# Working the feed-forward tiles of a query block inside the attention units of the next block

### What is the reference?

```python
x_norm = _layernorm(x, gamma, beta)
q, k = x_norm @ w_q, x_norm @ w_k      # per head, then l2-normalized
v = x @ w_v
align = jnp.einsum('bhqd,bhkd->bhqk', q, k)
resonance = 0.5 + 0.5 * jnp.tanh((align - 0.27) * 15.0)
modulation = resonance * gate_q[..., :, None] * gate_k[..., None, :]
fused = jnp.einsum('bhqk,bhkd->bhqd', modulation, v)
x = _layernorm(x + fused @ w_o + b_o)
# feed-forward; fp4_linear rounds both operands to a grid of 8 values, by blocks of 16
h = jax.nn.silu(fp4_linear(x, w_gate)) * fp4_linear(x, w_up)     # 704 wide
x = _layernorm(x + fp4_linear(h, w_down))
```

### What was edited?

The head groups are now innermost: unit (j, g) is query block j, head group g. The keys, values and queries of a unit are loaded for each unit, double buffered. Once the four units of block j-1 are done, its four tiles of 128 tokens go through the output projection and the feed-forward part, one tile for each unit of block j, cut into pieces that TensorE works at fixed groups of the unit (BEGIN and END name the group after which a piece comes; END pieces belong to the tile begun one unit earlier). The pieces use PSUM bank 6. The score groups are 4 and 2 banks (44 of them), and the sigmoids are kept in a longer ring. The gate's silu is made of a sigmoid on ScalarE and two multiplies on VectorE; the rounding to the grid and the layer norms of these tiles are on VectorE. The transposes of the feed-forward weights are placed in unit (0, 2). The last four tiles keep the old third stage.

```diff
-GROUPS = [4, 3, 3, 3, 4, 3, 3, 3, 3, 3] * 4
+GROUPS = [4, 2] * 20 + [2, 2, 2, 2]
 BANK = (0, 4)
+C_BANK = 6
 SUM_BANK = 7
 NGRP = len(GROUPS)
 FIRST = [sum(GROUPS[:g]) for g in range(NGRP)]
-SBUFS = 4
-assert sum(GROUPS) == KT * HG and NGRP % SBUFS == 0 and min(GROUPS) == 3
-def quads_with(g):
-    end = FIRST[g] + GROUPS[g]
-    return range(FIRST[g] // HG, end // HG)
+CYC = 6
+RES_CYCS = 4
+assert sum(GROUPS) == KT * HG and NGRP % 4 == 0
+NIN = 2 * 2 * len(PAIRS) + 1
+def sums_at(g):
+    at = {0: [], 40: [29], 42: [30], 43: [31]}
+    for c in range(10):
+        if c:
+            at[4 * c] = [3 * c - 1, 3 * c]
+        at[4 * c + 2] = [0, 1] if c == 0 else [3 * c + 1]
+    return at.get(g, [])
+assert sorted(k for g in range(NGRP) for k in sums_at(g)) == list(range(KT))
+FH = F // 2
+BEGIN = {7: "P", 19: "X", 23: "G0", 27: "G1", 31: "G2", 35: "G3"}
+END = {0: "H0", 3: "H1", 11: "D0", 15: "D1"}
+GATE_ACT = {25: 0, 29: 1}
+PREP = {3 + 4 * i: i for i in range(9)}
+NTAIL = HG
...
+        def units(fori, unit, before=lambda r: None):
+            for j in range(LOOP_FROM):
+                for g in range(HG):
+                    unit(j, g)
+            with fori(LOOP_FROM, NUNIT // HG) as j:
+                before(j - LOOP_FROM)
+                for g in range(HG):
+                    unit(j, g)
+        def begins(j, g):
+            return not isinstance(j, int) or j >= 1
+        def ends(j, g):
+            return not isinstance(j, int) or HG * j + g > HG
...
+            def load_unit(j, g, par):
+                b, i = j // QB, j % QB
+                for m, (pk, pq) in enumerate(PAIRS):
                     for hh in range(2):
                         o = hh * HROWS + m * HD
-                        sp.dma_start(ks[o:o + HD, :, c * tk:(c + 1) * tk],
-                                     kd[b, pk, bass.ds(g * HG * HD, HG * HD), c * tk:(c + 1) * tk]
-                                     .rearrange("(w e d) t -> e d w t", w=2, e=2)[hh]).then_inc(b_k[c], 16)
-                sp.dma_start(vt[:, c * vw:(c + 1) * vw],
-                             vd[b, g, :, c * CHUNK:(c + 1) * CHUNK, :].rearrange("p k e -> p (k e)"))\
-                  .then_inc(b_v[c], 16)
-            for r in range(NR):
-                sp.wait_ge(a_out[r], 16 * (NBLK - 1))
-            sp.wait_ge(a_outv, 16 * NG * NBLK)
-            sp.wait_ge(a_lo, NBLK)
-            for c in range(NCH):
-                load_chunk(0, c)
+                        rows = slice(g * HG * HD, (g + 1) * HG * HD)
+                        sp.dma_start(ks[o:o + HD, par],
+                                     kd[b, pk, rows, :].rearrange("(w e d) t -> e d w t", w=2, e=2)[hh])\
+                          .then_inc(b_in[par], 16)
+                        sp.dma_start(qs[o:o + HD, par],
+                                     qd[b, pq, rows, bass.ds(i * BLK, BLK)]
+                                     .rearrange("(w e d) t -> e d w t", w=2, e=2)[hh]).then_inc(b_in[par], 16)
+                sp.dma_start(vt[:, par, 0:KT * HG * HD], vd[b, g].rearrange("p k e -> p (k e)"))\
+                  .then_inc(b_in[par], 16)
...
+            def unit(j, g):
+                u, par = HG * j + g, g % 2
+                b, i = j // QB, j % QB
+                sp.wait_ge(b_ev, u + 1)
+                sp.sem_inc(sp_pass, 1)
+                first = isinstance(u, int) and u == 0
+                if not first:
+                    store_sums(j if g else j - 1, (g - 1) % HG)
+                for h in range(HG):
+                    sp.dma_start(gqb[32 * h:32 * h + 32, :],
+                                 gqd[b, g * HG + h:g * HG + h + 1, bass.ds(i * BLK, BLK)]
+                                 .to_broadcast([32, BLK])).then_inc(b_gq, 16)
+                if begins(j, g):
+                    k = u - HG
+                    wait(sp, l_r, k)
+                    sp.sem_inc(sp_pass, 1)
+                    sp.dma_start(m_x[:, :], x_tile[k]).then_inc(l_x, 16)
+                    sp.wait_ge(b_st, 16 * HG * u)
+                    sp.sem_inc(sp_pass, 1)
+                    load_sums(m_f[:, :, :], j - 1, g).then_inc(l_f, 16)
+                if g < HG - 1:
+                    load_unit(j, g + 1, 1 - par)
+                else:
+                    load_unit((j + 1) % (NUNIT // HG), 0, 1 - par)
+                if ends(j, g):
+                    store_out(u - HG - 1, (g - 1) % 2)
...
-            with act.Fori(0, NUNIT) as u:
-                for g in range(NGRP):
-                    n, b = GROUPS[g], BANK[g % 2]
-                    act.wait_ge(b_sc, u * NGRP + g + 1)
-                    act.activation(res[:, g % SBUFS, 0:n, :], ps[:, b:b + n, :], ACT.Sigmoid,
+            def unit(j, g):
+                u = HG * j + g
+                for n in range(NGRP):
+                    c, m, o = (NGRP // 2 * g + n // 2) % RES_CYCS, GROUPS[n], BANK[n % 2]
+                    act.wait_ge(b_sc, u * NGRP + n + 1)
+                    act.activation(res[:, c, o:o + m, :], ps[:, o:o + m, :], ACT.Sigmoid,
                                    scale=2 * SHARP / QK_UP ** 2, bias=-2 * SHARP * THRESH).then_inc(b_act, 1)
-            act.wait_ge(c_wt, 1)
+                    if n in GATE_ACT and begins(j, g):
+                        k, p = u - HG, GATE_ACT[n]
+                        act.wait_ge(l_G, 4 * k + p + 1)
+                        act.activation(m_sg[:, p * FH:(p + 1) * FH], ps[:, C_BANK, 0:FH], ACT.Sigmoid)\
+                           .then_inc(l_sg, 1)
+            units(act.Fori, unit)
...
+            def to_grid(dst, src, w, scales, xn, e, t):
+                src3, xn3, t3 = (a.rearrange("p (n e) -> p n e", e=16) for a in (src, xn, t))
+                scale, inv = scales[:, 0, 0:w // 16], scales[:, 1, 0:w // 16]
+                after(dve.tensor_reduce(scale, src3, AX_X, ALU.max, apply_absolute_value=True))
+                after(dve.tensor_scalar(scale, scale, 1 / 6, QUANT_EPS, ALU.mult, ALU.max))
+                after(dve.reciprocal(inv, scale))
+                after(dve.tensor_scalar(inv, inv, TIE_DOWN, None, ALU.mult))
+                after(dve.tensor_tensor(xn3, src3, bcast(inv, 16), ALU.mult))
+                after(dve.tensor_scalar(e.bitcast(I32), xn.bitcast(I32), EXPONENT, None, ALU.bitwise_and))
+                after(dve.tensor_scalar(e, e, ROUNDER, ROUNDER, ALU.mult, ALU.max))
+                after(dve.tensor_tensor(t, xn, e, ALU.add))
+                after(dve.tensor_tensor(t, t, e, ALU.subtract))
+                return dve.tensor_tensor(dst.rearrange("p (n e) -> p n e", e=16), t3, bcast(scale, 16), ALU.mult)
...
+            def begin_tile(k, par):
+                x1 = m_x1[:, par]
+                dve.wait_ge(l_P, k + 1)
+                dve.wait_ge(l_xb, k + 1)
+                dve.tensor_tensor(x1, ps[:, C_BANK, 0:D], m_x[:, :], ALU.add).then_inc(l_r, 1)
+                dve.wait_ge(l_r, k + 1)
+                after(normalize(x1, x1))
+                wait(dve, l_X, k)
+                to_grid(m_xq[:, :], x1, D, m_xs, m_xn[:, :], m_e[:, :], m_t[:, :]).then_inc(l_xq, 1)
+            def gates(k):
+                dve.wait_ge(l_X, k + 1)
+                dve.tensor_copy(m_xqT[:, :, :].rearrange("p c n -> p (c n)"), ps[:, C_BANK, 0:D]).then_inc(l_xT, 1)
+                for p in range(4):
+                    cols = slice(p % 2 * FH, (p % 2 + 1) * FH)
+                    if p < 2:
+                        dve.wait_ge(l_sg, 2 * k + p + 1)
+                        dve.tensor_tensor(m_tg[:, cols], ps[:, C_BANK, 0:FH], m_sg[:, cols], ALU.mult)\
+                           .then_inc(l_ge, 1)
+                    else:
+                        dve.wait_ge(l_G, 4 * k + p + 1)
+                        dve.wait_ge(l_ge, 4 * k + p)
+                        dve.tensor_tensor(m_hb[:, cols], ps[:, C_BANK, 0:FH], m_tg[:, cols], ALU.mult)\
+                           .then_inc(l_ge, 1)
+                dve.wait_ge(l_ge, 4 * k + 4)
+                wait(dve, l_H, 2 * k)
+                to_grid(m_hq[:, :], m_hb[:, :], F, q_s[:, 0], q_xn[:, :], q_e[:, :], q_t[:, :]).then_inc(l_hq, 1)
+            def end_unit(u):
                 dve.wait_ge(b_gq, 16 * HG * (u + 1))
+                wait(dve, b_st, 16 * HG * u)
                 dve.wait_ge(b_pv, (u + 1) * KT)
                 dve.tensor_tensor(fs[:, :], ps[:, SUM_BANK, :], gqb[:, :], ALU.mult).then_inc(b_ev, 1)
...
+                if ends(j, g):
+                    end_transposes(u - HG - 1)
+                if begins(j, g):
+                    begin_tile(u - HG, g % 2)
+                if ends(j, g):
+                    end_tile(u - HG - 1, (g - 1) % 2)
+                if begins(j, g):
+                    gates(u - HG)
+                if isinstance(j, int) and j == 0:
+                    if g == 0:
+                        dve.wait_ge(s_ffn, 16 * FFN_LOADS)
+                        for n in range(DC + NW):
+                            rows, w = (wdn[:, n, :], F) if n < DC else (wgu[:, n - DC, :], D)
```

(223 more changed lines are left out.)

169 lines of the change are left out of this document (78 added, 91 removed).

### What does the profiler show before the change?

The page is one execution under the profiler, slowest core; times in us unless marked ns, Lnnn a source line. Parts: engine busy times, 40 slices in busy tenths (PEclk is TensorE's granted clock), DMA queues, the critical chain, the costliest instruction groups (busy, mean ns, idle before and its releaser), DMA issues.

```text
span 4918.4 us, 79325 instructions
## 1 busy us (share of the span) xinstructions
PE 4445.6 (90%) x28777; PEld 1259.9 (26%) x28777; DVE 1063.8 (22%) x2973; ACT 4122.2 (84%) x3389; POOL 922.7 (19%) x1400
## 2 busy tenths in 40 slices
PE   7979999999999999999999999999999998888887
PEld 5631111111111111111111111111111114555555
DVE  6770000000000000000000000000000005999998
ACT  5669999999999999999999999999999994333332
POOL 2321111111111111111111111111111112333333
PEclk9989999999999999999999999999999999999998
DMA  3440001000100000010001000100010000111110
GB/s 112 123 102 12 12 12 38 14 15 15 35 12 12 25 25 12 12 33 20 15 12 37 12 12 12 37 12 12 12 43 14 14 12 22 33 32 32 32 32 22
DMA packets 150301, 135.38 MB, mean 28 GB/s; under 512 B 60640, under 2 KB 120544, under 8 KB 149984
## 3 DMA queue, kind: packets, MB, share of 16 engines
q1 hardware_dynamic: 116704, 87.81, 6.1%
q0 software_dynamic: 33280, 42.53, 3.2%
HBM read 87.77 MB, written 42.47 MB: 26 GB/s over the span
## 4 chain that ended last, share of the span: by engine, by line
ACT 50%; issue 26%; DVE 13%; PE 9%; DVEq 1%; POOL 1%; ACTq 0%; DMA 0%; SPq 0%; POOLq 0%
ACT room L586 49%; PE ps L1039 4%; PE ps L1025 3%; DVE lnc L864 2%; DVE q_t L912 1%; DVE x_s L805 1%; DVE lnc L862 1%; DVE room L739 1%; DVE lnc L866 1%; DVE lst L828 1%; DVE room L821 0%; DVE fs L782 0%; PE ps L978 0%; DVE st L693 0%; DVE x_s L797 0%
## 5 line engine op out<-in xcount | busy, mean ns | idle before, releaser
L586 ACT ACTIVATE room<-ps 128x1536 f32<-128x1536 f32 (+1 forms) x2560 | 3670.4, 1683 | 106.2 <-PE ps L1025 98.9
L1039 PE MATMUL ps<-room,vt 128*32 128x512 f32 x16384 | 2200.7, 609 | 11.5 <-DVE fs L782 11.5
L1025 PE MATMUL ps<-qs,room 64*128 64x512 f16 x8199 | 1557.3, 387 | 267.8 <-ACT room L586 182.6
L1025 PEld LDWEIGHTS ps<-qs,room 64*128 64x128 f16 x8199 | 288.6, 94 | 2275.4 <-ACT room L586 2032.8
L782 DVE TENSOR_TENSOR fs<-ps,gqb 128x512 f32<-128x512 f32 x64 | 44.3, 692 | 3683.1 <-PE ps L1039 3683.1
L482 POOL DMA_DIRECT2D fused_t<-fs x256 | 125.3, 489 | 3092.6 <-DVE fs L782 3055.0
L1039 PEld LDWEIGHTS ps<-room,vt 128*32 128x32 f32 x16384 | 323.3, 108 | 891.9 <-issue 891.9
L606 ACT ACTIVATE room<-room 128x256 f32<-128x256 f32 x64 | 26.7, 417 | 390.1 <-DVE room L872 390.1
L1093 PE MATMUL ps<-wguT,room 128*128 128x352 f32 x1024 | 322.8, 469 | 1.4 <-ACT room L628 1.4
L461 POOL DMA_DIRECT2D qs<-q_parts x528 | 269.0, 510 | 71.6 <-PE ps L1025 30.6
L1125 PE MATMUL ps<-wdnT,room 128*128 128x256 f32 (+1 forms) x768 | 229.1, 450 | 2.8 <-ACT room L622 2.8
(11 more groups left out here) (113 smaller groups left out, 2222.6 us busy)
## 6 DMA issues: line engine op xcount, KB each, us to landing
qs<-q_parts POOLq DMA_DIRECT2D x528, 32.0 KB, 2.1
room<-k_parts SPq DMA_DIRECT2D x256, 64.0 KB, 2.3
gqb<-q_gates POOLq DMA_DIRECT2D x256, 64.0 KB, 2.1
room<-in_L_attn_x_dram SPq DMA_DIRECT2D x16, 512.0 KB, 3.8
v_gated<-vz SPq DMA_DIRECT2D x64, 128.0 KB, 2.1
q_parts<-room SPq DMA_DIRECT2D x32, 256.0 KB, 2.2
k_parts<-room SPq DMA_DIRECT2D x32, 256.0 KB, 2.3
vt<-v_gated SPq DMA_DIRECT2D x32, 256.0 KB, 2.6
```

The lines of the kernel that those rows point to most:

```text
L586: act.activation(res[:, g % SBUFS, 0:n, :], ps[:, b:b + n, :], ACT.Sigmoid, scale=2 * SHARP / QK_UP ** 2, bias=-2 * SHARP * THRESH).then_i ...
L1025: ins = pe.matmul(ps[:, BANK[g % 2] + i, :], ks[o:o + HROWS, h // 2, kt * P:(kt + 1) * P], qs[o:o + HROWS, w2, h // 2, :], start=True, sto ...
L1039: ins = pe.matmul(ps[32 * h:32 * h + 32, SUM_BANK, :], vt[:, n * HD:n * HD + 32], res[:, g % SBUFS, n - FIRST[g], :], start=kt == 0, stop= ...
```

### How fast was the old version?

| | before |
|---|---|
| median time, 3 runs | 4934.2 us (4923.71 to 4936.15) |
| profiled execution | 4920.01 us, span 4918.4 us |
| PE, ACT, DVE, POOL busy | 90%, 84%, 22%, 19% of the span |
| first and last start of the multiply that ends a unit (64 of them) | 388.1 us, 4094.1 us |
| granted TensorE clock, mean | 0.977 |
| DMA, mean over the span | 28 GB/s |

### What did the forecast say?

TensorE was to become the bound, at 60 us of work a unit. 350 us before the first unit, 4 x 61 us without a tile, 60 x 64.3 us and 85 us gave 4537 us, stated as 4535, range 4370 to 4720 us.

### Did it help?

The kernel now needs 9.4% less time.

| | before | after |
|---|---|---|
| median time | 4935.2 us (4923.7 to 4936.9) | 4470.6 us (4468.4 to 4473.4) |
| ratio to before, 95% interval | | 0.9063 [0.9048, 0.9079] |
| span of the profiled execution | 4918.4 us | 4467.7 us |
| PE, ACT, DVE, POOL busy, share of the span | 90%, 84%, 22%, 19% | 93%, 90%, 35%, 4% |
| first and last start of the multiply that ends a unit | 388.1, 4094.1 us | 412.1, 4385.3 us |

The span fell by 450.7 us, and three terms make it up: the end lost 824.3 - 82.4 = 741.9 us, the first unit ends 24.0 us later, and 63 distances grew by 4.24 us each, 267 us (24.0 + 267 - 741.9 = -451).

The account below looks back on a forecast made before the run.

Parts of the forecast that it names:

- the end would shrink from 824 to 85 us: Third stage: 60 of 64 tiles leave the end, about 770 us; four tiles with filling and draining stay, about 85 us.
- the first unit would start about 20 us later: Before the first unit: 350 us, about 330 before, since its whole load now waits for the first stage's end.
- ScalarE sets the attention before: Attention units before the change: ScalarE's sigmoids set the time, 56.6 us needed of 58.8 us per unit.
- a unit's sigmoids would need nearly the same time in groups of 4 and 2: ScalarE in a unit: 56.6 us in the new groups, 57.4 us with two gate sigmoids, nearly no change.
- The two sizes of the forecast: ScalarE's sigmoids in a unit: 1.75 us for a four-bank group, an estimated 0.90 us for a two-bank one.
- a two-bank sigmoid is too short to hide the next four scores: Units: 0.9 us of sigmoid must hide four scores (0.60 us) and hand-overs, so idle time isn't made up.
- a unit with a tile has 60 us of work on TensorE: TensorE in a unit: 49.3 us of scores and sums plus 10.8 us for a tile, making TensorE the bound.
- the term for idle time that isn't made up: Units in the loop: 4 us added for idle time on TensorE or ScalarE, giving 64.3 us a unit.
- The 30 us of VectorE in a unit: VectorE in a unit: some 30 us of work, said to fit.
- The rival of a slower kernel: Units: pieces hide nothing, each group pair loses 0.3 us; 75.6 us a unit, about 5215 us; slower by over 0.3%: 0.04.
- the 71 us that the forecast gave as the point where the change stops paying: Units: the kernel turns slower than before if a unit takes above 71 us.

### Why was the prediction right, and where it was off?

The main cause of the measured outcome: 60 of the 64 feed-forward tiles left a stage of their own, in which one took 12.9 us, and cost 2.1 us each inside the attention units, because TensorE stood idle there for ScalarE and the pieces were put where it did. With the tiles left out of the units, the span was 4342.1 us against 4467.7 us with them; the tiles took TensorE's busy time in a unit from 50.1 to 60.0 us and the unit only from 61.1 to 63.2 us. With the sums of the key tiles in another order, so that the pieces came at points without a wait, the same tiles cost 9.7 us each and the kernel took 4916.1 us.

- That the end would shrink from 824 to 85 us was right: it is 82.4 us. That the first unit would start about 20 us later, as its whole load waits for the first stage, was right: its first scores came at 345.7 us against 326.1 us, and its end at 412.1 against 388.1 us.
- That ScalarE sets the attention before, and that a unit's sigmoids would need nearly the same time in groups of 4 and 2, was right in the main: that grouping alone, put into the kernel before, cost 1.2%, 0.93 us a unit, although it takes TensorE's busy time from 928 to 865 us of 1000. The two sizes of the forecast, 1.75 us from a four-bank sigmoid to the next start and an estimated 0.90 us from a two-bank one, were measured as 1.76 and 0.90 us. That a two-bank sigmoid is too short to hide the next four scores was right too: every second one in that kernel is followed 0.1 us late.
- That a unit with a tile has 60 us of work on TensorE was right in sum, in part by luck: it was busy 60.0 us, but the scores and sums took 50.1 us (forecast 49.3) and the tile 9.9 us (forecast 10.8), two errors that cancel. That this work sets the time is right in the stretches with a piece: with the matmuls of the gate and up pieces issued twice the span grew by 268 of the 283 us that the repeats are long.
- Mis-sized was the term for idle time that isn't made up. I meant to add 4 us to 60 us; 49.3 + 10.8 + 4 is 64.1 us and not the 64.3 us that went into the sum, a slip of 12 us in 60 units. The mean of the last 60 units was (4385.3 - 593.2)/60 = 63.2 us, so 3.2 us came on top of the work in place of 4. Of these, 0.8 us comes nearly all from the edge of the loop over query blocks, for which the forecast had no term (units without it take 62.4 us), and 2.4 us is idle time inside the unit. 60 x 1.1 = 66 us is the whole distance between the forecast of 4537 us (4535 as stated) and 4470.6 us. The 30 us of VectorE in a unit, a guess that no row stood behind, were 20.4 us, which made no difference.
- The rival of a slower kernel, that pieces hide nothing, was real though not what happened. The prediction gave it as a matter of chance and didn't look at where in TensorE's order the pieces stand; that they hid most of their time rests on this choice in the change, and here the forecast was lucky. In the change two key tiles are summed at one point and one at the next, and the piece follows the single one and the two scores behind it, where without a tile TensorE waited 1.06 us. With the sums spread one by one and all else kept, the piece comes behind a key tile's sums, where TensorE has no wait; its wait of 0.66 us stands elsewhere and stays, ScalarE starves, and the kernel took 4916.1 us, 9.7 us a tile. With units of 70.7 us in the loop it ends 0.4% under the kernel before, close to the 71 us that the forecast gave as the point where the change stops paying. Before that run I had put the sums' order down as indifferent wherever TensorE is full, and expected that kernel within 25 us of the change; it came out 446 us slower.
- What came back, 4.24 us in each of 63 distances, divides by the runs into 1.1 us for the groups of 4 and 2 (58.83 to 59.90 us), 1.2 us for the new order of the units with its sums and loads (to 61.14 us) and 1.9 us for the tiles (to 63.07 us). In the 1.2 us two things pull apart. A unit without a loop edge takes 1.65 us more (58.50 to 60.15 us), mainly because two-bank scores come 0.33 us late behind a pair of sums; no wait before a score or a sum of these units is put down to a transfer in the trace, so nothing is seen of the loads of keys and values for each unit. Against that, longer distances now come at every fourth unit and not at every second, which is 0.4 us a unit less. Spreading the sums without tiles brought nothing in the end (4336.6 against 4342.1 us): of the 1.9 us gained inside a unit 1.0 us was lost again at its two ends, and the rest went to a half-speed clock at the start of most units.

The Trainium skill, page "Perfetto Trace Analysis", section "Optimization Strategy", says of kernels with several regimes whose most-contended engine differs that "performance may be improved by interleaving those regimes". The trace agrees: a ScalarE-bound stage of 3769 us (first scores at 326.1 us, last unit's end at 4095 us) and a VectorE-bound one of 824 us became one stage with TensorE and ScalarE both busy 94 to 95%, and one of 82 us for the last four tiles.

### What carries over to other kernels?

When a stage is bound by one engine and another stage leaves that engine idle, working the second inside the first can take nearly all of it off: here 12.9 us a tile became 2.1. But TensorE, which here works the scores, sums and pieces in the order in which they are written, hides only what fits into a wait it really has at that point; so read from the timeline after which instruction it waits and how long, put each piece there, and, as the paired sums do here, move other work together so that the wait is long enough and stands where the piece is. The same pieces behind a key tile's sums, at a point without a wait, cost 446 us more.

### What did the runs show of the hardware?

TensorE's clock can fall to half without a long wait. In the kernel whose key tiles are summed one by one and whose units have no feed-forward tiles, waits of 0.38, 0.31 and 1.38 us one soon after another, none longer, were followed by a granted clock of 0.50, the lower of the two levels (1.2 of 2.4 GHz), for some 3 us, and the sums of two key tiles took 3.46 us in place of 1.92 us. The same waits don't always bring it: two units later, after waits of 0.39, 0.31 and 1.38 us, the granted clock stayed at 1.00 and the sums took 1.92 us. Between 1000 and 2000 us 12 units of 17 there began at the lower level, and 2 of 16 in the kernel after, both at a loop's edge. The Trainium skill, page "TensorE: Matmul & The Clock Gate", section "What's actually happening", names the same two levels and has the lower one as the state of an idle engine; the trace agrees with the levels, and shows the fall with no single wait over 1.38 us before it.

A pair of sums is cheaper than two single ones: two key tiles in a row take 1.85 us, one between score groups 0.99 to 1.00 us. And three scores cost TensorE what four cost, 0.54 us, where two cost 0.32 us, so that even groups save it work: the grouping of 4 and 2 alone took 5% off its busy time in a unit (54.6 to 51.8 us), in a kernel that it made 1.2% slower.
